# Masking the SiLU attention's scores inside PSUM by a matmul with an identity

## The edit

The tile `keep` (1 where the mask lets a key through, else 0) becomes `masked` (0 or -1e9, still bf16), made by the same GpSimd instruction. VectorE makes a bf16 copy of the identity once, before the scan. Each scores tile now begins with one matmul of that identity with the `masked` tile, repeated for both heads (512 columns in tiles 0 and 1, 256 in tile 2), and the score matmuls are added to it; the SiLU of the sum follows. All multiplications by `keep` are gone, and the value matmuls wait for the SiLUs instead. In VectorE's program, two of the expert layer's weighings (`weigh_half`) move ahead of the last `oT` copies of batch 1.

```diff
--- before.py
+++ after.py
@@ -51,6 +51,7 @@
 SQ_SHIFT = -0.75 * SQ_SCALE
 SQ_REST = 1 - SQ_SHIFT ** 2
 LARGEST_LOG = 81.8
+MASKED_SCORE = -1e9
 
 
 WARM_START, WARM_ROWS, WARM_COPY, WARM_NORM, WARM_GATHER = 10, 1, 2, 9, 4
@@ -176,7 +177,8 @@
         ident = fst["ident"]
         x_res = sb("x_res", [P, TILES, D])
         valid = sb("valid_tile", [P, TILES])
-        keep = sb("keep", [P, 2, NB, S], BF16)
+        masked = sb("masked", [P, 2, NB, S], BF16)
+        identb = sb("identb", [P, P], BF16)
         pickb = sb("pickb", [P, 32], BF16)
         mask_i = sb("mask_i", [P, 2, NB, S], I32)
         parts = sb("parts", [P, NB, S], BF16)
@@ -282,8 +284,7 @@
             skip_ready wconv_ready rows_psum taps_added aexp acol_ready conv_psum z_psum xc_ready xcm_ready zs_ready
             ssm_psum dt_psum part_hi parts_ready relu_ready exp_ready soft_ready small_ready lr_ready du_ready delta_ready
             b_psum c_psum da_ready c_ready dbu_ready h_ready hc_ready first_hc_ready last_hc_ready y_added
-            yg_ready mix_out keep_ready
-            xm_ready0 xm_ready1
+            yg_ready mix_out masked_ready identb_ready
             xk_full xk_high xk_rest xk_middle xk_low xk_slots xq_full xq_high xq_rest xq_middle xq_low xq_slots0 xq_slots1
             xq_psum xk_psum xv_psum xv_ready xv_taken xs_psum xa_ready xo_psum xo_ready x_out
             g_psum lg_ready gap_ready shares_ready gate_ready gt_psum gt_ready gb_psum e_psum weighed share_weighed
@@ -356,16 +357,6 @@
                 eng.wait_ge(s["share_weighed"], SHARED_UNITS.index(n) + 1)
             else:
                 eng.wait_ge(s["weighed"], 4 * (VECTOR_UNITS.index(n) + 1))
-
-        def mask_unit(n, i, eng, ops):
-
-            b, g = divmod(n, G)
-            heads = 2 if i < 2 else 1
-            eng.wait_ge(s["keep_ready"], 1)
-            eng.wait_ge(s["xa_ready"], 3 * n + i + 1)
-            part = weights[n % 3][:, 2 * i:2 * i + heads, :]
-            ops.tensor_tensor(part, part, keep[:, i // 2, b:b + 1, :].to_broadcast([P, heads, S]),
-                              ALU.mult).then_inc(s["xm_ready%d" % (i == 1)], 1)
 
         @block.sync
         def _(sp):
@@ -468,8 +459,8 @@
                 ins.then_inc(s["shift_ready"], 1)
 
             pool.wait_ge(s["ld_mask"], 32)
-            nc.gpsimd.tensor_scalar(keep[:, :, :, :], mask_i[:, :, :, :], 0.0, 0.0, ALU.is_equal,
-                                    ALU.is_equal).then_inc(s["keep_ready"], 1)
+            nc.gpsimd.tensor_scalar(masked[:, :, :, :], mask_i[:, :, :, :], 0.0, MASKED_SCORE, ALU.is_equal,
+                                    ALU.mult).then_inc(s["masked_ready"], 1)
             masked_rows(0)
 
             def weigh(p):
@@ -512,13 +503,8 @@
                     less_high_queries()
                 if p == PAIRS + 6:
                     low_queries()
-            mask_unit(0, 1, pool, nc.gpsimd)
             norm(1, 1)
-            for g in range(1, G):
-                mask_unit(g, 1, pool, nc.gpsimd)
             norm(2, 0)
-            for g in range(G):
-                mask_unit(G + g, 1, pool, nc.gpsimd)
             nc.gpsimd.memset(tails[:, :, :, KR:32], 0.0).then_inc(s["pads_zeroed"], 1)
             nc.gpsimd.memset(vaug[:, :, :, :], 0.0).then_inc(s["zeroed"], 1)
             pool.wait_ge(s["zeroed"], 2)
@@ -614,6 +600,7 @@
             convolved(0)
             dve.wait_ge(s["ld_mixer"], 16)
             v.tensor_copy(pickb[:, :], m["pick"])
+            v.tensor_copy(identb[:, :], ident).then_inc(s["identb_ready"], 1)
             v.tensor_scalar(acol[:, :, :], m["alog"].rearrange("p (a b) -> p a b", b=NS), LARGEST_LOG, None,
                             ALU.min).then_inc(s["consts"], 1)
             convolved(1)
@@ -876,21 +863,11 @@
                 dve.wait_ge(s["x_out"], b + 1)
                 v.tensor_tensor(rows_of(b), ps[:, SILU_OUT_BANK[b], 0:S], rows_of(b), ALU.add).then_inc(s["res"], 1)
 
-            def mask_weights(n):
-
-                mask_unit(n, 0, dve, v)
-                mask_unit(n, 2, dve, v)
-
-            mask_unit(0, 0, dve, v)
             mixed(1)
             moments(1, 1)
-            mask_unit(0, 2, dve, v)
             scaled(1, 1)
-            mask_weights(1)
-            mask_weights(2)
             outputs(0, 0)
             split_queries(1)
-            mask_weights(3)
             outputs(0, 1)
             outputs(0, 2)
             outputs(0, 3)
@@ -898,15 +875,11 @@
             moments(2, 0)
             scaled(2, 0)
             choose(2, 0)
-            mask_weights(G)
-            mask_weights(G + 1)
-            for g in range(2, G):
-                mask_weights(G + g)
-                outputs(1, g - 2)
-            outputs(1, G - 2)
-            outputs(1, G - 1)
             weigh_half(2, 0, 0, 0)
+            outputs(1, 0)
             weigh_half(2, 0, 0, 1)
+            for g in range(1, G):
+                outputs(1, g)
             add_silu(1)
             moments(2, 1)
             scaled(2, 1)
@@ -1572,6 +1545,8 @@
             def scores(b, g):
 
                 if g == 0:
+                    pe.wait_ge(s["masked_ready"], 1)
+                    pe.wait_ge(s["identb_ready"], 1)
                     pe.wait_ge(s["xk_slots"], 16 * 4 * len(SLOTS))
                     pe.wait_ge(s["xq_slots%d" % b], 16 * len(SLOTS))
                     if b == 0:
@@ -1584,24 +1559,26 @@
                     bank = SCORE_BANK[i]
                     if u >= 3:
                         pe.wait_ge(s["xa_ready"], u - 2)
+                    n = 2 if i < 2 else 1
+                    mm(ps[:, bank, 0:n * S].rearrange("p (j t) -> p j t", j=n), identb[:, :],
+                       masked[:, i // 2, b:b + 1, :].to_broadcast([P, n, S]), stop=False, skip_group_check=True)
                     if i < 2:
                         for k in range(2):
                             h = 4 * g + 2 * i + k
                             ins = mm(ps[:, bank, half_cols(k)], kz[:, h % 2, h // 2, :], q_slots[:, b, h // 2, :],
-                                     skip_group_check=True)
+                                     start=False, skip_group_check=True)
                     else:
                         for k in range(2):
                             hp = 2 * g + k
                             ins = mm(ps[64 * k:64 * k + 64, bank, 0:S], kz_last[:, hp].rearrange("p j k -> p (j k)"),
-                                     q_slots[:, b, hp, :], skip_group_check=True)
+                                     q_slots[:, b, hp, :], start=False, skip_group_check=True)
                     ins.then_inc(s["xs_psum"], 1)
 
             def values(b, g):
                 n = b * G + g
                 if n == 0:
                     pe.wait_ge(s["xv_ready"], 1)
-                pe.wait_ge(s["xm_ready0"], 2 * (n + 1))
-                pe.wait_ge(s["xm_ready1"], n + 1)
+                pe.wait_ge(s["xa_ready"], 3 * (n + 1))
                 if n >= 2:
                     pe.wait_ge(s["xo_ready"], n - 1)
                 if n == 0:
```

## What the kernel has to compute

```python
q = split_heads(query @ Wq.T + bq)            # 16 heads of 8
k = split_heads(key @ Wk.T + bk)
v = split_heads(value @ Wv.T + bv)
scores = jnp.einsum('bhqd,bhkd->bhqk', q, k) * SCALE
scores = jnp.where(mask == 0, NEG_INF, scores)     # NEG_INF = -1e9
attn = jax.nn.silu(scores)
out = jnp.einsum('bhqk,bhkd->bhqd', attn, v)
...
return out @ Wo.T
```

## Baseline

| | us |
|---|---|
| median of 3 runs (lowest, highest) | 201.6 (200.17, 201.72) |
| the profiled execution's own time | 199.41 |
| span of that execution, slowest core (all: 194.8 to 197.5) | 197.5 |
| TensorE matmul busy, share of the span | 162.4 (82%) |
| VectorE busy | 141.6 (72%) |
| ScalarE busy | 107.8 (55%) |
| GpSimd busy | 74.2 (38%) |
| chain that ended last: TensorE, VectorE, issue, ScalarE, GpSimd | 35%, 32%, 14%, 10%, 3% |

### Profiler output for the unedited kernel

One profiled execution on the slowest core, in us unless ns is written; L12 is line 12 of the kernel. 1 busy time (PEld: TensorE's weight loads), 2 busy tenths in 40 slices (PEclk: granted clock), 3 DMA queues, 4 the chain that ended last, 5 costly groups with the idle time before them and its releaser, 6 DMA issues.

```text
span 197.5 us, 2779 instructions; the slowest of 8 cores (194.8 to 197.5 us)
## 1 busy us (share of the span) xinstructions
PE 162.4 (82%) x901; PEld 96.8 (49%) x901; DVE 141.6 (72%) x321; ACT 107.8 (55%) x279; POOL 74.2 (38%) x71
## 2 busy tenths in 40 slices
PE   7589474887679777999967889689989999789992
PEld 2267341333344354645432664256455797445940
DVE  5477999999999999998687238976973006346445
ACT  3149996946578629799728356404736440139200
POOL 2154045657355867565352014821352000018010
PEclk9889799699999997899969799999999999999998
DMA  5899930000000000012001200000000000000000
GB/s 91 219 348 320 326 156 3 2 0 12 17 16 14 8 0 0 3 43 62 4 0 44 67 0 0 0 3 0 2 0 0 3 0 3 0 0 0 3 0 13
DMA packets 6893, 8.81 MB, mean 45 GB/s; under 512 B 2912, under 2 KB 5728, under 8 KB 6624
## 3 DMA queue, kind: packets, MB, share of 16 engines
q1 hardware_dynamic: 6880, 8.65, 15.1%
HBM read 7.20 MB, written 0.07 MB: 37 GB/s over the span
## 4 chain that ended last, share of the span: by engine, by line
PE 35%; DVE 32%; issue 14%; ACT 10%; DMA 3%; POOL 3%; SPq 1%; POOLq 0%; DVEq 0%; ACTq 0%
PE ps L1367 33%; DVE hst L715 14%; ACT ps L1133 3%; DMA w_inner<-pack_inner 3%; ACT att L1266 2%; DVE dbu L701 2%; ACT hst L1254 1%; DVE relu_u L845 1%; PE ps L1375 1%; DVE att L367 1%; DVE xn L576 1%; POOL att L350 1%; DVE parts L630 1%; DVE hc L940 1%; DVE oT L873 1%
## 5 line engine op out<-in xcount | busy, mean ns | idle before, releaser
L489 POOL TENSOR_TENSOR hc<-hst,cbc 128x1024 f32<-128x1024 f32 x14 | 33.0, 2359 | 31.6 <-DVE hst L715 31.6
L1367 PE MATMUL ps<-hc,w_first 128*128 128x512 f32 x64 | 33.1, 645 | 3.9 <-POOL hc L489 3.9
L1133 ACT ACTIVATE ps<-delta,acol 128x256 f32<-128x256 f32 x64 | 27.4, 469 | 12.6 <-DVE hst L715 12.5
L412 POOL TENSOR_TENSOR rstd<-veps,mhalf 128x2 f32<-128x2 f32 x10 | 7.1, 713 | 54.7 <-DVE veps L571 54.7
L715 DVE TENSOR_TENSOR_SCAN hst<-ps,hst,dbu 128x256 f32<-128x256 f32 x32 | 21.4, 731 | 0.5 <-issue 0.4
L701 DVE TENSOR_TENSOR dbu<-du,ps 128x1024 f32<-128x1024 f32 x16 | 19.5, 1218 | 1.3
L715 DVE TENSOR_TENSOR_SCAN hst<-ps,dbu 128x256 f32<-128x256 f32 x32 | 19.8, 670 | 0.0
L1367 PE MATMUL ps<-parts,pickb 96*128 96x256 bf16 x64 | 11.5, 283 | 9.8 <-ACT cbc L1141 9.8
L1367 PEld LDWEIGHTS ps<-hc,w_first 128*128 128x128 f32 x64 | 11.6, 197 | 15.4 <-issue 8.9
L1367 PE MATMUL ps<-parts 128*128 128x512 bf16 x63 | 17.4, 414 | 1.2 <-DVE parts L584 1.2
L1367 PEld LDWEIGHTS ps<-parts,pickb 96*128 96x128 bf16 x64 | 5.6, 102 | 16.8 <-ACT cbc L1141 12.3
(11 more groups left out here) (221 smaller groups left out, 337.1 us busy)
## 6 DMA issues: line engine op xcount, KB each, us to landing
w_soft<-pack_soft SPq DMA_DIRECT2D x1, 2060.0 KB, 17.5
w_xatt<-pack_xatt SPq DMA_DIRECT2D x1, 1041.0 KB, 11.1
q_slots<-qparts SPq DMA_DIRECT2D x16, 64.0 KB, 2.6
w_linatt<-pack_linatt SPq DMA_DIRECT2D x1, 897.0 KB, 19.1
w_moe<-pack_moe SPq DMA_DIRECT2D x1, 588.0 KB, 18.2
w_moe<-pack_moe SPq DMA_DIRECT2D x1, 580.0 KB, 19.7
w_mixer<-pack_mixer SPq DMA_DIRECT2D x1, 520.0 KB, 7.5
w_inner<-pack_inner SPq DMA_DIRECT2D x1, 512.0 KB, 6.4
```

Source lines behind the costliest of these rows:

```text
L412: nc.gpsimd.tensor_tensor(rstd[:, b, :], veps[:, b, :], mhalf[:, :], ALU.pow).then_inc(s["rstd_ready"], 1)
L489: nc.gpsimd.tensor_tensor(hc[:, p % 2], hst[:, 2 * i:2 * i + 2], cbc[:, p % 2].rearrange("p k (o t) -> p k o t", o=1) .to_broadcast([P, 2, ...
L1133: ins = a.activation(ps[:, DA_BANK[k], half_cols(dh)], delta[:, b, dh, :], ACT.Exp, scale=acol[:, dh, n:n + 1])
L1367: return nc.tensor.matmul(out, lhsT, rhs, start=start, stop=stop, **kw)
```

## Timing with the edit

The edit saved 0.56% of the run time.

| | before | after |
|---|---|---|
| median (lowest, highest), us | 200.43 (199.23, 201.85), 20 runs | 199.38 (197.76, 210.98), 20 runs |
| ratio, 95% interval | | 0.9944 (0.9922 to 0.9967) |
| span of the slowest core in the profiled execution | 197.5 | 197.3 |

The kernel became 0.6% faster, about 1.1 us. The 201.6 us shown further up was the median of three runs; over twenty the kernel before takes 200.43. The ratio leaves out three runs of the change that are counted as slow (199.87, 200.76 and 210.98 us; in the last the cores of one die had a granted clock of 0.80 to 0.83).

The account below looks back on a forecast made before the run. TensorE's program was taken to set the pace, interrupted by waits for VectorE. Batch 0 gaining 3 to 4 us and batch 1 losing 0.5 to 1 were summed to 2.5 to 3.5 us less: 198.4 us, range 195.8 to 201.8.

Parts of the forecast that it names:

- the first batch would end 3 to 4 us earlier: Batch 0 of the attention: waits filled, shorter scalings and faster matmuls together end it 3 to 4 us earlier.
- the clock would rise there: Batch 0: TensorE kept busier runs output matmuls at the higher clock, worth 1.6 us, value matmuls some 0.7.
- the identity matmuls fill TensorE's waits: Batch 0: about 2.5 us of added matmuls fill TensorE's waits for VectorE, which amount to 3.6 us.
- priced at 2.5 us a batch: Added identity matmuls on TensorE: 0.6 to 0.7 us a unit, some 5 us for eight units, 2.5 a batch.
- what follows the first batch would simply move with it: After batch 0: query-key products, their copies and the next norm move earlier with its 3 to 4 us.
- the second would lose 0.5 to 1 us: Batch 1: 2.5 us of matmuls added against 1.83 us of waits taken away, a loss of 0.5 to 1.
- two scalings that took 1.42 us beside a GpSimd multiplication: Batch 0's norm: VectorE's two scalings, 1.42 us beside a GpSimd multiplication, expected shorter without it; no size given.
- The feared other side: Batch 0: waits only shift, clock stays low, identity matmuls cost double; about 203.5 us; slower by over 1%: 0.12.

## Review

### Why the prediction got the direction and missed the size

The main cause: the change gains 3.6 us in the first batch of the SiLU attention and loses 1.9 in the second (means of eight cores), because a GpSimd fill of 1.8 us for a later layer (the longest of a few), no longer held back by GpSimd's multiplications, runs beside VectorE's two scalings of a norm on the critical path, which then take 1.97 us instead of 0.60 and leave TensorE idle for 1.47 us; on four of the eight cores a lower granted clock follows and costs 1.6 us more. With these fills moved 10 us earlier, and nothing else changed, the second batch took 18.8 to 18.9 us on all cores instead of 20.2 or 21.8, and the kernel 196.47 us, a ratio of 0.9796 (0.9742 to 0.985) to the kernel before, against 0.9944 (0.9922 to 0.9967) with the change as it is.

The prediction said 198.4 us (195.8 to 201.8) and 2.5 to 3.5 us saved; 199.38 us and 1.1 us saved were measured. The time is inside the range, the saving is less than half of the least that was named. It also gave 0.64 to faster by over 1% and 0.24 to within 1%, and the gain was 0.6%. Its level was off as well: it started from 201.6 us, the median of three runs, where twenty give 200.43. The start was 1.2 us too high and the saving some 2 us too large; that the two partly cancel is luck. Its own terms, 3 to 4 us gained and 0.5 to 1 lost, add up to 2 to 3.5 us and not 2.5 to 3.5.

- That the first batch would end 3 to 4 us earlier held: 18.2 us from the first scores to the addition became 14.65.
- That the clock would rise there held, but not for the reason given. The granted clock of that stretch, between 0.83 and 0.91 before, became 1.00 on all cores, and the 16 output matmuls went from 3.62 to 2.05 us. The prediction had the identity matmuls fill TensorE's waits and so raise the clock. In a kernel that leaves them out, and with them the mask, the clock of that stretch was 1.00 on all cores too and the output matmuls took 2.05 us. Taking the multiplications off VectorE and GpSimd was enough for it; that alone took TensorE's wait for the scalings from 1.86 to 0.93 us.
- The identity matmuls were priced at 2.5 us a batch. Left out altogether, they gave back 0.8 us in the first batch and 2.0 in the second, so the term was somewhat high for the second and much too high for the first. There they added 1.7 us of TensorE's busy time (12.0 to 13.7) and took 0.9 us out of its idle time (1.8 to 0.9).
- That what follows the first batch would simply move with it, and that the second would lose 0.5 to 1 us, is the step that failed. With the fills out of the way it loses nothing (18.9 us before and after). As the change stands it loses 1.3 us on the four cores that keep the full clock and 2.9 on the four where it falls. The prediction had seen the effect itself, two scalings that took 1.42 us beside a GpSimd multiplication in the first batch, and counted only the place where the change removes the neighbour. It never asked what GpSimd does next when its multiplications are gone.
- 0.7 us more was lost before the first scores. The score matmuls most likely wait there for the DMA of the queries, and the first identity matmuls stood behind that wait; with the first unit's three put ahead of it the loss was 0.3. That rest was not explained. The prediction had no term for this place.
- The feared other side, identity matmuls at half clock in the first batch, did not come: the clock there was 1.00 on all cores.

The rival cause, that the second batch loses its time to the identity matmuls themselves, falls by two runs. With the fills moved and all identity matmuls kept the loss was gone. And with the same fills put beside the scalings in the kernel before, which has no identity matmul, the second batch took 20.2 to 20.5 us on all eight cores, against 18.9 or 19.0 on seven (20.3 on the eighth, at the lower clock); that kernel's total (four runs from 200.51 to 212.13 us) was too scattered to show it.

How much the lower clock costs beyond the gap is read within one execution of the changed kernel: 21.8 us against 20.2 between cores that run the same program. It is not a fixed price: in the kernel before with the fills put beside the scalings, cores at the lower clock took 20.4 or 20.5 us against 20.2 or 20.3. Why was not examined. Nor does it fall on every core: in the second batch it fell on 16 of 32 core records of kernels with the collision and on 2 of 24 of those without it. That the gap on TensorE brings it is therefore likely, and not shown core by core.

### What to carry to other kernels

When work is taken off an engine that is not the bottleneck, look at what that engine does next: its later instructions move forward until a semaphore stops them, and may land beside something critical. Give idle-time work such as fills a wait that puts it where nobody needs the other engine. Compare landmarks on all cores, not the total alone: a change of 1.1 us was here a gain of 3.6 us and losses of 2.6 us, most of which did not belong to the idea. And a clock that rises as forecast does not prove the reason for it: a run without the added matmuls showed that they were not what raised it.

### What the runs showed of the hardware

In the changed kernel VectorE's scalings of 128x128 f32 from SBUF to SBUF made no visible headway while GpSimd filled SBUF: with a fill of 0.18 us begun at 113.47 and one of 1.80 running from 113.59 to 115.39 us, both scalings, issued from 113.57 on, ended only by 115.54, within 0.15 us of the fill's end. Their durations were 1.7 and 1.9 us (read on core 2), against 0.60 for both together without the fills. They were issued while the short fill still ran and 0.02 us ahead of the long one, and yet ended after both. A copy from PSUM to SBUF beside the same fill took 0.42 us, as elsewhere, and one beside the fill in the kernel before 0.41 us. The Trainium skill's page "SBUF — State Buffer", section "Who interferes with whom", says that an operation such as `tensor_scalar` in a two-port mode and a GpSimd instruction take one shared pair of ports as an exclusive lock for a whole instruction; these traces agree in the blocking, with the numbers above, and do not show the mode.

The same gap on TensorE can be followed by a lower granted clock or not: after a wait of 1.46 or 1.47 us on all eight cores of the changed kernel it was 0.92 over the second batch on four of them and 1.00 on the other four. On core 0, one of the first four, it was 0.54 from 118 to 121 us, so nearly all of that time at the lower of the two levels, 1.2 and 2.4 GHz. The Trainium skill's page "TensorE: Matmul & The Clock Gate", section "Part 1: The HAM clock gate (the "warmup" mystery)", says that the clock is set by how busy TensorE has been; this case agrees in so far as the first batch, where TensorE was idle for 4.5 of 19.6 us before (core 7, granted clock 0.83) and for 0.9 of 14.6 after (core 0), had 1.00 on all cores after. Why four cores differ from four in the second batch is not shown.
